# First attention step's front half moved into the last slots of a projection sweep, and V rows loaded in one transfer

## The chip, the cores and the metric

The kernel runs on one core of a Trainium2 chip. The metric is device time in microseconds of one execution, the median of several runs. A profiled execution gives the trace. Engines are named as the profile names them: PE is TensorE's matrix product, PEld its weight load, DVE is VectorE, ACT is ScalarE, POOL is GpSimd, SP is SyncE, which issues most DMAs. "SPq" and "ACTq" are the instructions with which SP and ACT issue DMAs.

## The reference

One transformer layer on 4096 tokens of width 1024, in float32: attention per token, then a routed feed-forward half. The part that matters here:

```
q, k = rope(layernorm(x) @ Wq.T + bq), rope(layernorm(x) @ Wk.T + bk)   # 16 and 8 heads of 64
v = layernorm(x) @ Wv.T + bv                                            # 8 heads of 64
feat(u) = concat(sin(R u/|u|), cos(R u/|u|)) / 8                        # random features
out[s, h] = feat(q[s, h]) @ (feat(k[s, h//2])^T v[s, h//2])             # each token by itself
x1 = x + layernorm(out @ Wo.T + bo)
```

There is no mixing between tokens: a token's 16 query heads meet its own 8 K and V heads. After that come a router (the better half of all tokens) and the feed-forward network on those tokens.

## The kernel before

**The sweeps.** Tokens stand in 8 blocks of 512. `attention_phase` first runs 128 slots g (`ALL` = 128). In each, TensorE makes one 128x512 product p_mm of 24 matmuls (`product`, L1112): 64 slots for K and V, then 64 for Q. A product lands in one of three PSUM banks. ScalarE squares it (`square`, L993), VectorE ropes it into p_stacked (`rope`, L814, four instructions), and TensorE projects it on the random features (`unit`, L1135) into p_pair_ps. Each unit e is then drained by ScalarE (`drain`, L1003), scaled by its norms on GpSimd (`scale`, L719), reduced to a fraction of a turn on VectorE (`fraction`, L829 and L831), turned into sines on ScalarE (`sine`, L1007) and stored to feat_scratch by SyncE (`store_feature`, L574). These steps lag behind the product by fixed numbers of slots: a unit of the Q sweep belongs to slot e + 2, its fraction to slot e + 7, its sine to slot e + 8 and its store to slot e + 9. Norms are summed for four tiles at a time (`norms`, L1122), rooted on ScalarE (`root`, L997), inverted on VectorE (`invert`, L822), stored to memory (L559) and read back spread over the lanes (`spread_norms`, L569).

**Weight pieces.** Weights come in 48 pieces. ScalarE loads a piece itself (`load_piece`, L969) into one of four raw buffers, makes its high half (L984), and VectorE the low half (L795). Piece i may be loaded only when the low half of piece i - 4 is done. Pieces 32 to 39 belong to slots 124 to 127, 40 to 43 to slot 128 and 44 to 47 to slot 129.

**The attention steps.** Then follow 32 steps t, four to a block, each on 128 tokens. ScalarE lays out a K tile (`lay_out`, L1046, m_kf<-m_kraw). TensorE makes scores (`scores_of`, L1164, 64 small matmuls into m_att_ps). VectorE multiplies them by a mask that keeps a token's own pairs (`mask`, L860, two instructions). TensorE makes the context (`context_of`, L1180). ScalarE and VectorE split it (`context_high`, L1034; `context_low`, L866), and TensorE multiplies it by Wo in two halves (`output`, L1196). Layer norm, residual (L743) and router score of the step before run beside it. TensorE's order in a step is: scores of t, output half 0 of t - 1, context of t, output half 1 of t - 1.

**Between the two.** The chains of the last units are not over after slot 127. Slots 128 to 136 carry them on; `tail_at(t)` puts slots 128 and 129 into step 0, 130 and 131 into step 1, and so on. Every engine works strictly in its written order:

- TensorE: slot 127, scores of step 0, slots 128 and 129, context of step 0, scores of step 1, output half 0 of step 0. Context 0 waits for the last rope and the last root.
- ScalarE: slots up to 127, K layout of step 0, slots 128 and 129, K layout of step 1, context high halves of step 0, slot 130.
- VectorE: slots up to 128, mask of step 0, slot 129, context low halves.
- SyncE: slots up to 127, the output bias, slots 128 and 129, the router's weights, Q and V of block 1 (`load_block`), the K tile of step 2, slots 130 and 131.

SyncE loads Q and V of block 0 in slot 121 and those of block 1 and later in steps 0, 4, 8 and so on. Q of a block is one DMA of 2 MB (L591, m_qf). V is 1 MB in sixteen DMAs of 64 KB, each for 8 lanes (L595, m_vg):

```
for c in range(SUBS):
    for g in range(KV_HEADS):
        first = c * HEAD + g * SUB
        sp.dma_start(vg[b][first:first + SUB, :, :], v_rows[blocks - 1 - bk, c, g]).then_inc(block_in[b], 16)
```

The PSUM banks of the steps lie over those of the sweep: scores over the two transpose banks, the context over the third product bank and the norms' bank, outputs over the two p_pair_ps banks.

Of the kernel before, what the change touches and what calls it, by code (L numbers as in the profile page):

```python
# [5 lines left out]
P = 128  # L6
# [215 lines left out]
GROUP = P // KV_HEADS  # L222


def attention_phase(nc, x, w_qkv_t, b_qk, identity, head_sums, cos_t, sin_t, features, phase, v_bias, w_o_t, own_token, o_bias,
# [7 lines left out]

    tokens, width = x.shape
# [14 lines left out]
    TAIL = UNIT_LAG + SCALE_LAG + 2  # L249
    MM_BANKS, STAGES, STACKS, SPREADS, RAWS = 3, 10, 3, 4, 4  # L250
# [18 lines left out]
    BLOCK_DMAS = 1 + SUBS * KV_HEADS  # L269
    assert SUBS == HALVES == 2 and SUB * KV_HEADS == HEAD  # L270

    with ExitStack() as ctx:
# [46 lines left out]
        vg = [sb(f"vg{b}", [P, GROUPS, HEAD]) for b in range(2)]  # L319
        qf[1] = sb("qf1", [P, Q_TILES, TOK_BLOCK])  # L320
        kf[1] = sb("kf1", [P, P // SUB, KV_HEADS, SUB])
        att = [sb(f"att{b}", [P, 2, PAIRS, PER_TILE, HEADS]) for b in range(2)]
        bo = sb("bo", [P, width])
        kraw = [sb(f"kraw{b}", [P, KV_HEADS, P]) for b in range(2)]
        kf[0] = sb("kf0", [P, P // SUB, KV_HEADS, SUB])
# [89 lines left out]
        v_rows = v_scratch.rearrange("(b n c t) (g d) -> b c g t n d", n=GROUPS, c=SUBS, t=SUB, d=HEAD)  # L415
# [106 lines left out]
        def _(sp):  # L522
# [56 lines left out]
            def load_block(bk):  # L579
# [189 lines left out]
        def _(dve):  # L769
# [63 lines left out]

            def slot(g):
# [84 lines left out]
            for g in range(ALL + 1):  # L919
                slot(g)  # L920
            dve.wait_ge(own_in, 32)
            for t in range(tiles + 2):
                if t < tiles:
                    mask(t)
# [10 lines left out]
                if t == 0:  # L935
                    slot(ALL + 1)
                if 0 < t <= tiles:
                    add_bias(t - 1, 0)
# [10 lines left out]
                if 0 < t <= tiles:  # L949
                    add_bias(t - 1, 1)  # L950
# [10 lines left out]
                if t:  # L961
                    for g in tail_at(t):
                        slot(g)

        @block.scalar
        def _(act):
# [70 lines left out]
            def lay_out(t):  # L1037
# [8 lines left out]
                nc.scalar.activation(kf[t % 2][:], kraw[t % 2][:].rearrange("p g (n t) -> p n g t", t=SUB), ACT.Copy).then_inc(k_laid, 1)  # L1046
# [5 lines left out]
            act.wait_ge(consts_in, 16 * 5)  # L1052
            for g in range(ALL):
                slot(g)
# [862 lines left out]
```

## Time and profile before

| | |
|---|---|
| median of 3 runs | 2960.17 us (2960.09 to 2963.94) |
| profiled execution | 2954.74 us |
| span of its trace | 2953.0 us |
| PE busy | 2794.6 us (95%) |
| DVE, ACT, POOL busy | 1708.4, 811.4, 480.2 us |
| last sweep product ends, first output product starts | 923.7, 957.3 us |

Times in the trace are microseconds from the span's start. An engine's idle time matters only where TensorE waits for its work. Sweeps take the first 924 us, the attention steps end near 1420, the rest is the feed-forward half, which the change doesn't touch.

### The profile page before, as it was taken

The page shows a single profiled execution, that of the slowest core. Times are in us where ns is not written, and L with a number is a line of the kernel's source. Part 1 is how long each engine was busy: PE and PEld are TensorE (multiplying, and loading weights), DVE is VectorE, ACT ScalarE, POOL GpSimd, SP SyncE. Part 2 cuts the span into 40 slices and gives each one's busy share as a digit, 9 for nine tenths or more (in the row PEclk, how much of TensorE's full clock was granted, in tenths as well). Part 3 has the DMA queues.
Part 4 walks back from the last instruction along what each step waited for, and adds up shares of the span by engine and source line. Part 5 has one row for each costly group of instructions (what it writes and reads, how often), then busy time and mean ns, then how long its engine had stood idle before and what let it go on. Part 6 is the DMA issues. An engine that isn't in the chain of part 4 may idle for free. (4 is left out here: it accounts for less than half of the span.)

```text
span 2953.0 us, 41470 instructions
## 1 busy us (share of the span) xinstructions
PE 2794.6 (95%) x15924; PEld 2190.6 (74%) x15924; DVE 1708.4 (58%) x2510; ACT 811.4 (27%) x1114; POOL 480.2 (16%) x514
## 2 busy tenths in 40 slices
PE   7999999999997999999699999999978999999995
PEld 6777776666664778877578888888866888888884
DVE  6887777777777566678444544443443444434444
ACT  3333334343344222222322112212232212122121
POOL 0222221112111344333400010000033000000003
PEclk9999999999998999999799999999999999999997
DMA  6566634445465676773421121111125111111112
GB/s 219 192 230 210 204 126 132 147 155 181 143 182 168 182 179 165 176 190 80 152 75 51 43 79 50 50 45 55 43 100 200 43 50 50 43 52 47 50 36 78
DMA packets 227140, 343.46 MB, mean 116 GB/s; under 512 B 51952, under 2 KB 118128, under 8 KB 226992
## 3 DMA queue, kind: packets, MB, share of 16 engines
q1 hardware_dynamic: 212272, 298.42, 33.5%
q0 software_dynamic: 9536, 33.58, 3.2%
q10 hardware_dynamic: 5184, 9.44, 1.0%
q8 instruction: 99, 1.62, 0.2%
q14 instruction: 49, 0.40, 0.0%
HBM read 248.67 MB, written 92.70 MB: 116 GB/s over the span
## 5 line engine op out<-in xcount | busy, mean ns | idle before, releaser
L1541 DVE TENSOR_TENSOR f_acc<-f_o_ps,f_acc 128x512 f32<-128x512 f32 x512 | 345.6, 688 | 234.7 <-PE f_o_ps L1806 234.0
L1784 PE MATMUL f_h_ps<-f_xt_hi,f_w_hi 128*128 128x512 f32 x1024 | 403.5, 394 | 11.8 <-DVE f_xt_lo L1548 11.8
L1806 PE MATMUL f_o_ps<-f_w_hi,f_h_hi 128*128 128x512 f32 x1024 | 402.0, 393 | 11.8 <-DVE f_acc L1541 10.1
L1784 PE MATMUL f_h_ps<-f_xt_hi,f_w_lo 128*128 128x512 f32 x1024 | 400.5, 391 | 0.0
L1784 PE MATMUL f_h_ps<-f_xt_lo,f_w_hi 128*128 128x512 f32 x1024 | 400.5, 391 | 0.0
L1806 PE MATMUL f_o_ps<-f_w_lo,f_h_hi 128*128 128x512 f32 x1024 | 400.4, 391 | 0.0
L1806 PE MATMUL f_o_ps<-f_w_hi,f_h_lo 128*128 128x512 f32 x1024 | 400.1, 391 | 0.0
L1654 ACT ACTIVATE f_w_hi<-f_raw 128x1024 fp32r<-128x1024 f32 x128 | 135.1, 1056 | 884.5 <-DMA f_raw<-in_w 876.6
L814 DVE SCALAR_TENSOR_TENSOR p_stacked<-p_mm,p_bias,p_cs 64x512 f32<-64x512 f32 x384 | 287.9, 750 | 137.7 <-ACT p_squares L993 88.0
L1529 DVE TENSOR_TENSOR f_w_lo<-f_raw,f_w_hi 128x1024 fp32r<-128x1024 f32 x128 | 156.3, 1221 | 335.5 <-ACT f_w_hi L1654 335.5
L719 POOL TENSOR_TENSOR p_stage<-p_stage,p_spread 128x512 f32<-128x512 f32 x128 | 170.2, 1334 | 514.9 <-DMA p_spread<-norm_scratch 485.2
L1806 PEld LDWEIGHTS f_o_ps<-f_w_hi,f_h_hi 128*128 128x128 f32 x1024 | 193.6, 189 | 54.4 <-DVE f_acc L1541 11.8
L1784 PEld LDWEIGHTS f_h_ps<-f_xt_hi,f_w_hi 128*128 128x128 f32 x1024 | 193.7, 189 | 53.1 <-issue 6.9
L1534 DVE TENSOR_TENSOR f_h_lo<-f_act_out,f_h_hi 128x512 fp32r<-128x512 f32 x128 | 92.7, 725 | 227.8 <-ACT f_h_hi L1666 226.9
L1784 PEld LDWEIGHTS f_h_ps<-f_xt_hi,f_w_lo 128*128 128x128 f32 x1024 | 193.3, 189 | 40.7
L1806 PEld LDWEIGHTS f_o_ps<-f_w_hi,f_h_lo 128*128 128x128 f32 x1024 | 193.4, 189 | 40.6
L1806 PEld LDWEIGHTS f_o_ps<-f_w_lo,f_h_hi 128*128 128x128 f32 x1024 | 193.7, 189 | 40.0
L1784 PEld LDWEIGHTS f_h_ps<-f_xt_lo,f_w_hi 128*128 128x128 f32 x1024 | 193.8, 189 | 39.5
L1112 PE MATMUL p_mm<-p_h_hi,region_a_hi 128*128 128x512 f32 x512 | 218.2, 426 | 2.1 <-DVE region_a_lo L795 2.1
L1112 PE MATMUL p_mm<-p_h_lo,region_a_hi 128*128 128x512 f32 x512 | 202.4, 395 | 0.0
L1112 PE MATMUL p_mm<-p_h_hi,region_a_lo 128*128 128x512 f32 x512 | 202.2, 395 | 0.0
L1663 ACT ACTIVATE f_act_out<-f_h_ps,f_bias 128x512 f32<-128x512 f32 x128 | 87.0, 679 | 196.6 <-PE f_h_ps L1784 195.0
(247 smaller groups left out, 4430.5 us busy)
## 6 DMA issues: line engine op xcount, KB each, us to landing
f_raw<-in_w SPq DMA_DIRECT2D x128, 512.0 KB, 3.6
p_spread<-norm_scratch SPq DMA_DIRECT2D x256, 128.0 KB, 3.7
feat_scratch<-p_stage SPq DMA_DIRECT2D x128, 256.0 KB, 2.6
p_xt<-in_x SPq DMA_DIRECT2D x32, 512.0 KB, 4.0
m_kraw<-feat_scratch SPq DMA_DIRECT2D x32, 512.0 KB, 7.8
m_qf<-feat_scratch SPq DMA_DIRECT2D x8, 2048.0 KB
m_xr<-in_x SPq DMA_DIRECT2D x32, 512.0 KB, 7.1
out_x<-m_xr SPq DMA_DIRECT2D x32, 512.0 KB, 4.4
```

The source lines that it names most:

```text
L719: nc.gpsimd.tensor_tensor(stage[e % STAGES][:], stage[e % STAGES][:], spread[e % SPREADS][:], ALU.mult).then_inc(scaled, 1)
L814: last = nc.vector.scalar_tensor_tensor(out=stacked[n % STACKS][j][c * HEAD:(c + 1) * HEAD, :], in0=mm[g % MM_BANKS][rows, :], scalar=bias ...
L1112: last = nc.tensor.matmul(bank[:], a, b, start=(k == 0 and t == 0), stop=(k == KT - 1 and t == 2))
L1529: nc.vector.tensor_tensor(lo, src, hi.bitcast(F32), ALU.subtract).then_inc(piece_l, 1)
L1534: nc.vector.tensor_tensor(h_lo[q % 2][:, f, :], act_out[f][:], h_hi[q % 2][:, f, :].bitcast(F32), ALU.subtract).then_inc(h_l, 1)
L1541: nc.vector.tensor_tensor(acc[at], o_ps[j % O_BANKS][:], acc[at], ALU.add).then_inc(added, 1)
L1654: nc.scalar.activation(hi, src, ACT.Copy).then_inc(piece_h, 1)
L1663: nc.scalar.activation(act_out[f][:], h_ps[q % 2][f][:], ACT.Gelu_apprx_tanh, bias=bias[:, bass.ds(c * FT + f, 1)]).then_inc(gelu_done, 1)
L1784: last = nc.tensor.matmul(h_ps[b][f][:], a, w, start=(k == 0 and t == 0), stop=(k == KT - 1 and t == 2))
L1806: last = nc.tensor.matmul(o_ps[j % O_BANKS][:], a, b, start=(f == 0 and t == 0), stop=(f == FT - 1 and t == 2))
```

## The change

**V.** The lanes of a V block are numbered (token in its group, head) and no longer (half, head, token in its half). With that the sixteen DMAs become one over 128 lanes; each run in memory is 256 B as before. The K layout and the table own_token follow the new numbering: the layout's innermost step in its source is now a K head apart, its output stays dense.

**Step 0.** TensorE makes the scores of step 0 at the end of slot 125 and its context at the end of slot 127. ScalarE's first K layout follows its slot 124, VectorE's first mask its slot 126. The context's banks are dealt anew, so that it lies on the banks of products 125 and 126, and it waits for the rope before the last. Slot 128 follows on TensorE, slot 129 after the scores of step 1. On VectorE and ScalarE the two slots 128 and 129 become a written list, `late_slots`. SyncE's and GpSimd's order stays as it was, apart from the V loads.

```diff
-    BLOCK_DMAS = 1 + SUBS * KV_HEADS
+    BLOCK_DMAS = 2
+    FIRST_SCORES, FIRST_MASK = ALL - 3, ALL - 2
...
-        kf[1] = sb("kf1", [P, P // SUB, KV_HEADS, SUB])
+        kf[1] = sb("kf1", [P, P // SUB, SUB, KV_HEADS])
...
         att_ps = [ps(f"att_ps{r}", [P, 4 * P]) for r in range(2)]
+        ctx_ps = [ps(f"ctx_ps{b}", [P, 4 * P]) for b in range(2)]
         route_ps = ps("route_ps", [P, 4 * P])
-        ps("past_mm", [P, 4 * P])
-        ctx_ps = [ps(f"ctx_ps{b}", [P, 4 * P]) for b in range(2)]
+        ps("past_norms", [P, 4 * P])
...
-        v_rows = v_scratch.rearrange("(b n c t) (g d) -> b c g t n d", n=GROUPS, c=SUBS, t=SUB, d=HEAD)
+        v_rows = v_scratch.rearrange("(b n t) (g d) -> b (t g) n d", n=GROUPS, t=GROUP, d=HEAD)
...
-                for c in range(SUBS):
-                    for g in range(KV_HEADS):
-                        first = c * HEAD + g * SUB
-                        sp.dma_start(vg[b][first:first + SUB, :, :], v_rows[blocks - 1 - bk, c, g]).then_inc(block_in[b], 16)
+                sp.dma_start(vg[b][:], v_rows[blocks - 1 - bk]).then_inc(block_in[b], 16)
...
+            def late_slots():                       # VectorE
+                rope(ALL - 1, QK - 1)
+                dve.wait_ge(p_done, units_through(QK - 2))
+                for c in range(SUBS):
+                    context_low(0, c)
+                for i in pieces_at(ALL):
+                    low_piece(i)
+                mask(1)
+                for i in pieces_at(ALL + 1):
+                    low_piece(i)
+                for g in (ALL, ALL + 1):
+                    for e in units_at(g - SCALE_LAG):
+                        fraction(e)
+                invert(batch_at(ALL))
...
-            for g in range(ALL + 1):
+            for g in range(ALL):
                 slot(g)
-            dve.wait_ge(own_in, 32)
-            for t in range(tiles + 2):
-                if t < tiles:
+                if g == FIRST_MASK:
+                    dve.wait_ge(own_in, 32)
+                    mask(0)
+            late_slots()
+            for t in range(1, tiles + 2):
+                if 1 < t < tiles:
                     mask(t)
...
-                nc.scalar.activation(kf[t % 2][:], kraw[t % 2][:].rearrange("p g (n t) -> p n g t", t=SUB), ACT.Copy).then_inc(k_laid, 1)
+                nc.scalar.activation(kf[t % 2][:], kraw[t % 2][:].rearrange("p g (n t) -> p n t g", t=SUB), ACT.Copy).then_inc(k_laid, 1)
...
+            def late_slots():                       # ScalarE
+                for i in loads_at(ALL):
+                    load_piece(i)
+                square(ALL - 1, QK - 1)
+                for c in range(SUBS):
+                    context_high(0, c)
+                lay_out(1)
+                for e in units_at(ALL - 1):
+                    drain(e)
+                for i in pieces_at(ALL):
+                    high_piece(i)
+                for i in loads_at(ALL + 1):
+                    load_piece(i)
+                for e in units_at(ALL):
+                    drain(e)
+                root(batch_at(ALL))
+                for i in pieces_at(ALL + 1):
+                    high_piece(i)
+                for g in (ALL, ALL + 1):
+                    for e in units_at(g - SCALE_LAG - 1):
+                        sine(e)
             for g in range(ALL):
                 slot(g)
-            lay_out(0)
-            for t in range(tiles + 2):
+                if g == FIRST_SCORES - 1:
+                    lay_out(0)
+            late_slots()
+            for t in range(1, tiles + 2):
...
                 for e in units_at(g):                # TensorE, slot(g)
                     unit(e)
+                if g == FIRST_SCORES:
+                    scores_of(0)
+                if g == ALL - 1:
+                    context_of(0)
...
                 if t == 0:
-                    pe.wait_ge(roped, QK)
-                    pe.wait_ge(rooted, BATCHES)
+                    pe.wait_ge(roped, QK - 1)
...
-            for t in range(tiles + 1):
+            slot(ALL)
+            for t in range(1, tiles + 1):
                 if t < tiles:
                     scores_of(t)
-                if t == 0:
-                    for g in tail_at(t):
-                        slot(g)
+                if t == 1:
+                    slot(ALL + 1)
```

## Rows read from the trace of the kernel before

**Rows 1.** The page's first line.

```profile
span 2953.0 us, 41470 instructions
```

**Rows 2.** Stretches: length, busy us (PE, PEld, DVE, ACT, POOL), clock, DMA share, GB/s.

```profile
923.70:957.30 33.60, 12.49 (x212) 6.61 (x212) 26.62 (x36) 17.61 (x27) 5.59 (x4) 0.63 0.68 218
...
1048.40:1318.10 269.70, 269.70 (x3453) 216.31 (x3451) 183.29 (x326) 63.87 (x78) 106.64 (x120) 1.00 0.70 174
```

**Rows 3.** PE's timeline in the seam: start, length, instruction, idle before it.

```profile
932.41 1.98 PE L1164 MATMUL m_att_ps<-m_qf,m_kf 64*64 64x64 f32 x64 [6.75 <-ACT m_kf L1046]
...
947.18 1.99 PE L1180 MATMUL m_ctx_ps<-m_att,m_vg 64*64 64x64 f32 x64 [4.93 <-ACT p_inverse L997]
955.40 1.99 PE L1164 MATMUL m_att_ps<-m_qf,m_kf 64*64 64x64 f32 x64 [6.23 <-ACT m_kf L1046]
...
964.08 1.16 PE L1180 MATMUL m_ctx_ps<-m_att,m_vg 64*64 64x64 f32 x64
```

**Rows 4.** PE's timeline, 1038 to 1047.

```profile
1044.61 1.98 PE L1180 MATMUL m_ctx_ps<-m_att,m_vg 64*64 64x64 f32 x64 [6.23 <-DVE m_att L860]
```

**Rows 5.** SyncE's queue, 840 to 892.

```profile
871.91 18.63 SPq L595 DMA_DIRECT2D m_vg<-v_scratch  x16
```

**Rows 6.** SyncE's queue, 890 to 985.

```profile
942.30 0.38 SPq L591 DMA_DIRECT2D m_qf<-feat_scratch  x1
...
963.81 0.53 SPq L605 DMA_DIRECT2D m_kraw<-feat_scratch  x1
```

**Rows 7.** VectorE's timeline, 890 to 985.

```profile
901.64 0.49 DVE L829 TENSOR_SCALAR p_spread<-p_stage,p_phases 128x512 f32<-128x512 f32 x1 [9.09 <-POOL p_stage L719]
...
918.95 1.29 DVE L795 TENSOR_TENSOR region_a_lo<-p_raw,region_a_hi 128x512 fp32r<-128x512 f32 x2
...
929.28 3.04 DVE L814 SCALAR_TENSOR_TENSOR p_stacked<-p_mm,p_bias,p_cs 64x512 f32<-64x512 f32 x4 [1.24 <-issue]
```

**Rows 8.** VectorE's groups, 890 to 960: busy us, mean ns, idle before.

```profile
L795 DVE TENSOR_TENSOR region_a_lo<-p_raw,region_a_hi 128x512 fp32r<-128x512 f32 x8 | 7.3, 953 | 0.0
...
L795 DVE TENSOR_TENSOR region_b_lo<-p_raw,region_b_hi 128x512 fp32r<-128x512 f32 x8 | 5.0, 682 | 0.0
L831 DVE SCALAR_TENSOR_TENSOR p_stage<-p_spread,p_stage 128x512 f32<-128x512 f32 x7 | 4.8, 692 | 0.2
L860 DVE TENSOR_TENSOR m_att<-m_att_ps,m_own 128x512 f32<-128x512 f32 x4 | 3.9, 1046 | 0.4 <-PE m_att_ps L1164 0.4
...
L866 DVE SCALAR_TENSOR_TENSOR m_ctx_lo<-m_ctx_ps,m_ctx_hi 128x512 fp32r<-128x512 f32 x2 | 1.3, 686 | 2.5 <-ACT m_ctx_hi L1034 2.5
```

**Rows 9.** ScalarE's timeline, 890 to 985.

```profile
939.10 0.71 ACT L1007 ACTIVATE p_stage<-p_stage,p_phases 128x512 f32<-128x512 f32 x1
...
951.65 0.63 ACT L984 ACTIVATE region_b_hi<-p_raw 128x512 fp32r<-128x512 f32 x1 [0.81 <-DMA p_raw<-in_w_o_t]
952.29 1.28 ACT L1007 ACT_TABLE_LOAD   x1
...
968.88 1.06 ACT L1046 ACTIVATE m_kf<-m_kraw 128x1024 f32<-128x1024 f32 x1 [11.56 <-DMA m_kraw<-feat_scratch]
```

**Rows 10.** DMA issues by line: count, KB each, median us to landing.

```profile
p_raw<-in_w_o_t ACTq DMA_DIRECT2D x16, 256.0 KB, 4.5
```

**Rows 11.** Two stretches of block 2's load, columns as in rows 2.

```profile
1017.00:1020.00 3.00, 3.00 (x73) 2.36 (x72) 1.93 (x8) 0.00 (x0) 0.89 (x3) 1.00 1.02 352
1023.00:1029.00 6.00, 6.00 (x86) 4.79 (x85) 2.67 (x4) 1.33 (x3) 0.00 (x0) 1.00 0.59 109
```

**Rows 12.** SyncE's queue, the pieces that touch 1023 to 1029.9.

```profile
1021.37 8.62 SPq L595 DMA_DIRECT2D m_vg<-v_scratch  x12
```

**Rows 13.** SyncE's queue, 978 to 1032.

```profile
1012.79 1.45 SPq L591 DMA_DIRECT2D m_qf<-feat_scratch  x1
...
1030.09 1.21 SPq L614 DMA_DIRECT2D m_xr<-in_x  x2
```

**Rows 14.** GpSimd's timeline, 1020 to 1060.

```profile
1035.60 2.41 POOL L743 TENSOR_TENSOR m_xr<-m_xr,m_y 128x1024 f32<-128x1024 f32 x1 [14.59 <-DMA m_xr<-in_x]
```

More of the change, by code:

```diff
@@ L318, in attention_phase @@
         qf[0] = sb("qf0", [P, Q_TILES, TOK_BLOCK])
-        vg = [sb(f"vg{b}", [P, GROUPS, HEAD]) for b in range(2)]
+        vg = [sb("vg0", [P, GROUPS, HEAD])]
+        att = [sb(f"att{b}", [P, 2, PAIRS, PER_TILE, HEADS]) for b in range(2)]
         qf[1] = sb("qf1", [P, Q_TILES, TOK_BLOCK])
-        kf[1] = sb("kf1", [P, P // SUB, KV_HEADS, SUB])
-        att = [sb(f"att{b}", [P, 2, PAIRS, PER_TILE, HEADS]) for b in range(2)]
+        vg.append(sb("vg1", [P, GROUPS, HEAD]))
+        kf[1] = sb("kf1", [P, P // SUB, SUB, KV_HEADS])
         bo = sb("bo", [P, width])
         kraw = [sb(f"kraw{b}", [P, KV_HEADS, P]) for b in range(2)]
-        kf[0] = sb("kf0", [P, P // SUB, KV_HEADS, SUB])
+        kf[0] = sb("kf0", [P, P // SUB, SUB, KV_HEADS])
         ctx_hi, ctx_lo = [None] * 2, [None] * 2
@@ L934, in _ @@
                     sure_route.hot(dve, 0)
-                if t == 0:
-                    slot(ALL + 1)
-                if 0 < t <= tiles:
+                if t <= tiles:
                     add_bias(t - 1, 0)
@@ L948, in _ @@
                     sure_route.choose(dve, route_rank, route_over)
-                if 0 < t <= tiles:
+                if t <= tiles:
                     add_bias(t - 1, 1)
@@ L960, in _ @@
                     nc.vector.tensor_copy(first_kept[:, SURE_AT:tiles], sure_route.sel[:])
-                if t:
-                    for g in tail_at(t):
-                        slot(g)
+                for g in tail_at(t):
+                    slot(g)
         @block.scalar
@@ L1052, in _ @@
             act.wait_ge(consts_in, 16 * 5)
+            def late_slots():
[19 more added lines that the diff above has]
+                        sine(e)
             for g in range(ALL):
                 slot(g)
-            lay_out(0)
-            for t in range(tiles + 2):
+                if g == FIRST_SCORES - 1:
+                    lay_out(0)
+            late_slots()
+            for t in range(1, tiles + 2):
                 tail = tail_at(t)
-                for g in tail if t == 0 else tail[:1]:
+                for g in tail[:1]:
                     slot(g)
@@ L1066, in _ @@
                         context_high(t, c)
-                if t:
-                    for g in tail[1:]:
-                        slot(g)
+                for g in tail[1:]:
+                    slot(g)
         @block.tensor
@@ L1202, in _ @@
                 slot(g)
-            for t in range(tiles + 1):
+            slot(ALL)
+            for t in range(1, tiles + 1):
                 if t < tiles:
                     scores_of(t)
-                if t == 0:
-                    for g in tail_at(t):
-                        slot(g)
+                if t == 1:
+                    slot(ALL + 1)
                 r = 2 * (t - FIRST_ROUND)
-                if t:
-                    output(t - 1, 0)
+                output(t - 1, 0)
                 if 0 <= r < Router.ROUNDS:
@@ L1217, in _ @@
                     context_of(t)
-                if t:
-                    output(t - 1, 1)
+                output(t - 1, 1)
                 if 0 <= r < Router.ROUNDS:
@@ L1846, in shape_constants @@
         "phase": np.tile(np.repeat(np.array([[0.0, 0.0], [0.25, 0.25 * TURN]], f32), HEAD // 2, axis=0), (P // HEAD, 1)),
-        "own_token": np.tile(np.eye(GROUP // 2, dtype=f32), (2 * KV_HEADS, 1)),
+        "own_token": np.tile(np.repeat(np.eye(GROUP // 2, dtype=f32), KV_HEADS, axis=0), (2, 1)),
         "order_masks": np.stack([earlier, same, same & (row[:, None] < row[None, :]), np.ones((P, P), bool)], 1).astype(f32),
```

## The prediction

> **What bounds the kernel now.** The page's own time comes first [rows 1]: the sum below is made against this execution, 2954.74 us, of which 1.7 lie outside its span of 2953.0. Then the stretches around the seam between the Q sweep and the attention steps [rows 2]. From 1048.4 to 1318.1 TensorE is busy for all of 269.7 us: nothing that another engine gains there can shorten the run. From 923.7 (last product) to 957.3 (first output product of step 0) it is busy for 12.5 of 33.6 us, at a granted clock of 0.63. So the reader should look for time in the seam, and in the few steps between it and 1048.
>
> TensorE's timeline names the waits in the seam [rows 3]: 6.75 us for the first K layout, then for roots and squares, 4.93 before the first context step, 6.23 for the second K layout. One more hole lies later, 6.23 us before the context at 1044.61, and that step took 1.98 us where the one at 964.08 took 1.16 [rows 3, 4].
>
> Next SyncE's queue, since V is loaded there. Block 0's sixteen V pieces hold it from 871.91 for 18.63 us; only then, from 890.5, can the norms of the batch behind it be stored [rows 5]. VectorE pays: its fraction at 901.64 came 9.09 us late, behind GpSimd, which had no norms [rows 7]. VectorE and ScalarE never make this up before the sweep ends, because ScalarE's load of a weight piece waits for VectorE's low half of an earlier piece, and the square behind that load feeds the next rope. That is why the seam is so long. At 942.30 the queue issues block 1's Q, then sixteen V pieces, and at 963.81 the K tile of step 2; ScalarE waits 11.56 us for that tile, until 968.88 [rows 6, 9]. This last wait matters most below. It is off the path today only because TensorE is itself late.
>
> **Part 1, V in one transfer.** In block 2, after Q has landed, twelve pieces took 8.62 us, 0.72 each, so sixteen take 11.5 [rows 12]. The DMA engines were 0.59 busy then, and 1.02 while Q moved [rows 11]. The bytes and the 256-byte runs stay the same. The upper bound for one transfer is 11.5 us (nothing gained); the lower one is the Q stretch's 352 GB/s, 3 us for 1 MB [rows 11]. I take the same packets on fully busy engines: 11.5 x 0.59 / 1.02 = 6.6 us, a saving s of 4.9 us per block. Why fully busy: a piece writes 8 lanes, the new transfer 128, as the Q load does.
>
> The rows show 0.59 for pieces of eight lanes. The Trainium skill ("DMA: Bandwidth & Descriptors", section "Why a DMA increments its semaphore by 16 and not by 1") says a transfer is split over the largest number of engines, at most 16, that divides the slowest dimension: 8 for a piece, 16 for the whole, by which an estimate is 5.8 us in place of 6.6. The same page of the Trainium skill, section "Specifications", speaks against a large gain: it asks for 512 B or more for line rate, and these runs stay at 256 B; by that alone V would stay nearer to 11.5.
>
> Where s counts: (a) block 0's norms, so VectorE's stall of 9.09 becomes 4.2; (b) the K tile of step 2, behind block 1's V; (c) block 2. There the x tile issued at 1030.09 behind V reaches GpSimd at 1035.60 after 14.59 us of waiting, VectorE's in-order queue holds the next mask behind that, and TensorE's hole of 6.23 follows [rows 4, 13, 14]. With s it becomes 1.3. The clock need not fall, which it did there (1.98 against 1.16 us: 0.8). Together (c) gives -4.9 - 0.8 = -5.7 us. Blocks 3 to 7 give nothing: TensorE has no hole there [rows 2].
>
> **Part 2, step 0 moved into the sweep.** Scores after product 125, mask after VectorE's slot 126, context after product 127. The work is the same; TensorE's order alone would take out most of the waits of [rows 3]. The first K layout goes behind ScalarE's slot 124, whose last sine waits for VectorE's fraction of 901.64 [rows 7]; product 125 ends two slots of 6.8 us before 923.7, near 910, and the scores come after it, so no wait is added there. The mask, 1.95 us [rows 8], now stands between VectorE's low halves of slot 126 and its rope of slot 127, in the lagging chain. But the larger cost is in `late_slots`: the sines of units 120 and 121, which stood in ScalarE's slots 128 and 129, now stand behind the last four weight pieces. SyncE is in order: slot 129 stores unit 120, and block 1's Q, V and the K tile of step 2 are queued behind that store. So the chain to follow is: low halves of pieces 34, 35 -> ... -> sine of 120 -> Q -> V -> K tile 2 -> scores of step 2.
>
> Before, those low halves end at 920.24 and that sine at 939.81 [rows 7, 9], 19.6 us. After, from 920.24 - 4.9 = 915.3, with durations of [rows 7, 8, 9, 10]:
> - slot 126: hop over ScalarE's load and square 1.24, rope 3.04, fraction 0.49 + 0.69 = 1.2, two low halves 1.9, mask 1.95: 924.6
> - slot 127: rope 3.04, fraction 1.2, two low halves 1.9: 930.8
> - late: hop 1.24, rope 3.04, two context lows 1.3, four low halves 2.5: 938.9
> - the last of pieces 44 to 47 can only now be loaded: 4.5 to landing, high half 0.6, table load 1.28, sine 0.7: 946.0.
>
> That is 30.7 us and an end 6.2 later than before, in spite of s. Q is issued at 942.30 + 6.2 = 948.5. From Q's issue to the next issue behind V block 2 took 17.3 us [rows 13] and block 1 21.5 [rows 6]; block 1 shared its DMA engines with the four weight pieces, which are now in before Q starts, so I take 17.3. With s off and 5.07 from the K issue to the layout [rows 6, 9]: 948.5 + 17.3 - 4.9 + 5.1 = 966.0, against 968.88: -2.9. The bounds are 960.6 (VectorE's stall in the sweep gone altogether, 4.2 more; each pair of low halves at 1.3, as at 918.95) and 970.2 (Q and V in 21.5 less s).
>
> What TensorE does meanwhile: its first output product needs unit 126 drained, behind the last weight load: near 940 in place of 957.4. The second needs unit 127 drained, now behind the sine of 121: 946.0 + 0.7 + 0.6, and it takes at most the 6.7 us of the first one, from 957.4 to 964.1 [rows 3], so it ends near 954. Then TensorE waits some 13 us for the scores of step 2, which need the K layout at 966.0 + 1.05. So 17 us won at the front of the seam shrink to 2.9 at its end. What follows (mask 2, norms of the last batch, step 3) hangs on the same K tile and the same queue, and shifts by the same 2.9. The slow clock after the idle stretch costs what it costs today at 957.3.
>
> **Edits costed at nothing.** K's layout reads with a stride; if it doubled from 1.05 us ScalarE, busy for 63.87 of 269.7 us [rows 2], would still hide it; in the seam it would cost 1 us. PSUM banks, SBUF order and the mask's table change no instruction's size.
>
> **Sum.** -2.9 - 5.7 = -8.6 us: 2954.74 becomes 2946.1. The runs shown have a median of 2960.17, 5.4 above the profiled one; on their scale the forecast is 2951.6.
>
> **The rivals.**
> 1. Slower: V in one transfer takes as long as its pieces. For: the runs stay at 256 B, and 0.59 could be what such runs allow. The Trainium skill's 512 B ("DMA: Bandwidth & Descriptors", "Specifications") stands on this side. Against: eight lanes a piece, and the full share in the Q stretch. With s in it, the K tile moves by 6.9 - 2s and block 2 by -s - 0.8. At s = 0 (the clock term gone too) this is 6.9 slower, 2967.1; it turns at s = 2.0 to 2.3, a V transfer of about 9.3 us.
> 2. The norms of block 0 gain nothing, as they must still pass Q and V on the same queue: then (a) fails and the K tile comes 2.0 later than today: -3.7, 2956.5. For: what they feed came only at 901.64 today, long after their store was issued. Against: what lies ahead of them is shorter by s.
> 3. The whole front gain holds, because the K tile is not late (the sine lands earlier, or TensorE's scores of step 2 don't need it so soon): another 13 us, 2938.6. The queue order speaks against it.
> 4. The move does nothing because ScalarE still lays out K late: the layout needs only its slot 124, done well before 910, so this is nearly excluded.
>
> **Numbers.** Chances: forecast 0.56 (its own range 2944 to 2956), rival 1 0.16, rival 2 0.18, rival 3 0.06, others 0.04. A measurement here tells about 0.2%, 5.9 us, from no change: the bound is 2954.3 and 2966.1. The forecast lies below it in nine cases of ten, rival 3 and a third of rival 2 too: faster 0.64. Rival 1 lies at the upper bound and counts as slower with what stands beside it, 0.16; the rest, 0.20, is the same. The range of 2942 to 2962 leaves out rival 3 and most of rival 1.
>
> **What would show it.** Right: one V row per block in SyncE's timeline, DMA share near 1 behind Q, the fraction of slot 123 at 897 in place of 901.64; first context near 928, no wait for a K layout before it; the sine of unit 120 at 946 and Q at 948.5; a wait of some 13 us before the scores of step 2, near 967; the hole at 1044.61 under 2 us. Wrong: a V transfer over 9 us; Q issued before 944 or after 952; a new hole in the sweep at products 126 or 127; a hole in the blocks after 1048.

## The result and the profile after

The changed kernel took 2945.54 us (median of 5 runs, 2943.9 to 2951.49), the kernel before 2960.09 beside it on the same chip. The ratio is 0.9961, with a 95% interval of 0.9947 to 0.9976: 7 to 16 us faster. By the medians it is 14.6 us, where the forecast had 8.6. The profiled execution took 2945.2 us against 2954.74 [rows 1], 9.5 us less: the kernel before was profiled some 5 us under its median, the changed kernel close to its own.

The page's first line after:

```profile
span 2943.4 us, 41359 instructions
```

The same stretch of the seam, and the dense stretch, which now begins at 1042.8 (columns as in [rows 2]):

```profile
923.70:957.30 33.60, 22.87 (x271) 14.34 (x269) 23.19 (x32) 15.55 (x23) 3.86 (x3) 0.90 0.59 187
1042.80:1312.00 269.20, 269.14 (x3449) 215.51 (x3448) 182.10 (x323) 84.94 (x78) 106.80 (x120) 1.00 0.68 178
```

TensorE is busy for 22.87 of these 33.6 us, where it was 12.49. Most of what is won here is lost again a little later, as TensorE's timeline shows (this answers to [rows 3, 4]):

```profile
927.00 1.16 PE L1223 MATMUL m_ctx_ps<-m_att,m_vg 64*64 64x64 f32 x64
...
933.69 1.16 PE L1208 MATMUL m_att_ps<-m_qf,m_kf 64*64 64x64 f32 x64
...
938.71 0.47 PE L1239 MATMUL m_y_ps<-region_a_hi,m_ctx_hi 128*128 128x512 f32 x1 [2.85 <-ACT p_stage L1019]
...
965.46 1.99 PE L1208 MATMUL m_att_ps<-m_qf,m_kf 64*64 64x64 f32 x64 [13.68 <-ACT m_kf L1062]
...
991.22 1.68 PE L1223 MATMUL m_ctx_ps<-m_att,m_vg 64*64 64x64 f32 x64 [2.69 <-DVE m_att L876]
...
1037.43 1.98 PE L1223 MATMUL m_ctx_ps<-m_att,m_vg 64*64 64x64 f32 x64 [3.81 <-DVE m_att L876]
```

The first context comes at 927.00 in place of 947.18, the first output 18.6 us earlier than before. Then TensorE stands for 13.68 us in one piece, waiting for the K layout of step 2. Of 18.6 us, 5.4 are left when the scores of step 2 start. The hole of block 2 is still there, with 3.81 us where it had 6.23, and the context behind it again took 1.98 us.

SyncE's queue at the three loads (answers to [rows 5, 6, 13]):

```profile
872.76 0.38 SPq L594 DMA_DIRECT2D m_qf<-feat_scratch  x1
873.35 0.77 SPq L595 DMA_DIRECT2D m_vg<-v_scratch  x1
...
885.30 1.16 SPq L562 DMA_DIRECT2D norm_scratch<-p_inverse  x4
...
947.07 0.38 SPq L594 DMA_DIRECT2D m_qf<-feat_scratch  x1
947.65 1.70 SPq L595 DMA_DIRECT2D m_vg<-v_scratch  x1
949.40 9.64 SPq L605 DMA_DIRECT2D m_kraw<-feat_scratch  x1
...
1008.04 0.37 SPq L594 DMA_DIRECT2D m_qf<-feat_scratch  x1
1008.63 1.81 SPq L595 DMA_DIRECT2D m_vg<-v_scratch  x1
1010.54 11.07 SPq L614 DMA_DIRECT2D m_xr<-in_x  x2
```

V is one row per block. But the instruction behind it in blocks 1 and 2, which only issues a smaller transfer, now holds the queue for 9.64 and 11.07 us: a large part of the queue time of the sixteen pieces has passed to whatever stands next. The norms of block 0 are stored at 885.30; before, V's pieces held the queue until 890.5 [rows 5].

What VectorE, ScalarE and GpSimd make of it (answers to [rows 7], [rows 9] and [rows 14], in this order):

```profile
893.85 0.48 DVE L829 TENSOR_SCALAR p_spread<-p_stage,p_phases 128x512 f32<-128x512 f32 x1
```

```profile
899.97 2.08 ACT L1062 ACTIVATE m_kf<-m_kraw 128x1024 f32<-128x1024 f32 x1
...
943.87 1.54 ACT L1023 ACTIVATE p_stage<-p_stage,p_phases 128x512 f32<-128x512 f32 x2
...
963.39 1.92 ACT L1062 ACTIVATE m_kf<-m_kraw 128x1024 f32<-128x1024 f32 x1 [16.86 <-DMA m_kraw<-feat_scratch]
```

```profile
1028.43 2.41 POOL L743 TENSOR_TENSOR m_xr<-m_xr,m_y 128x1024 f32<-128x1024 f32 x1 [12.16 <-DMA m_xr<-in_x]
```

VectorE's stall of 9.09 us is gone altogether. The first of the two sines at 943.87, unit 120, ends near 944.6, and Q follows at 947.07. The K layout of step 2 starts at 963.39, after 16.86 us of waiting for its tile. Every K layout takes about 2.0 us where it took 1.06.

The page's DMA part after: all packets, and issues with KB and median us to landing:

```profile
DMA packets 201667, 343.45 MB, mean 117 GB/s; under 512 B 18288, under 2 KB 92656, under 8 KB 201520
...
m_qf<-feat_scratch SPq DMA_DIRECT2D x8, 2048.0 KB, 11.0
...
m_vg<-v_scratch SPq DMA_DIRECT2D x8, 0.2 KB, 15.0
```

V is issued 0.6 us after Q and lands 15.0 - 11.0 = 4.0 later from its own issue: 4.6 us behind Q by these medians of eight blocks (by each DMA's own landing 4.2, 4.7 and 7.3 in blocks 0, 1 and 2). The packets tell how. Eight blocks of V are 8 MB, 32768 runs of 256 B. In the trace of the kernel before, 32896 packets have 256 B and 32768 have 1024 B; in the changed kernel's, 128 and 40960. So 32768 packets of 256 B have become 8192 of 1024 B: four runs travel in one packet.

### The profile page after: what moved, and what is told of

Same layout as the page of the kernel before. It is cut to its first block and busy times, and to the rows that moved or that the text cites. A ratio compares the mean times of both kernels' runs of the same rounds, so it can differ in the third digit from the quotient of the medians.

```text
span 2943.4 us, 41359 instructions
## 1 busy us (share of the span) xinstructions
PE 2791.4 (95%) x15924; PEld 2188.9 (74%) x15924; DVE 1704.1 (58%) x2510; ACT 843.0 (29%) x1114; POOL 480.5 (16%) x514
## 5 line engine op out<-in xcount | busy, mean ns | idle before, releaser
L1825 PEld LDWEIGHTS f_h_ps<-f_xt_lo,f_w_hi 128*128 128x128 f32 x1024 | 193.7, 189 | 39.4
```

Source lines behind the costliest of these rows:

```text
L1825: last = nc.tensor.matmul(h_ps[b][f][:], a, w, start=(k == 0 and t == 0), stop=(k == KT - 1 and t == 2))
```

## The experiments

All are timed against the kernel before on the same chip. "Scores 2" and "scores 12" are the starts of these steps' scores in TensorE's timeline, counted from the end of product 127, so that what happens earlier in the sweep doesn't count; step 12 lies behind the last hole. These columns are of one profiled execution each, which can lie well off the median: 2958.85 us for the move alone, 2927.86 for the earlier sine.

| kernel | median us | ratio, 95% interval | product 127 ends | scores 2 | scores 12 |
|---|---|---|---|---|---|
| before | 2960.09 | 1 | 923.69 | 47.2 | 197.4 |
| changed | 2945.54 | 0.9961 [0.9947, 0.9976] | 926.06 | 39.4 | 188.6 |
| V alone | 2940.43 | 0.9944 [0.9926, 0.9963] | 923.52 | 39.9 | 182.6 |
| move alone | 2969.74 | 1.0037 [1.0022, 1.0052] | 926.38 | 50.4 | 198.3 |
| sine 120 earlier | 2938.58 | 0.9938 [0.9921, 0.9954] | 922.07 | 30.6 | 176.3 |
| x first | 2942.18 | 0.9947 [0.9930, 0.9963] | 925.04 | 38.8 | 178.4 |
| both of these | 2933.85 | 0.9922 [0.9903, 0.9941] | 923.13 | 30.5 | 173.9 |
| V alone, x first | 2940.38 | 0.9937 [0.9919, 0.9955] | 929.00 | 40.1 | 176.9 |
| V in 8 pieces | 2952.66 (one) | - | 924.44 | 44.4 | 192.1 |
| K layout read densely | 2938.20 (one) | - | 928.82 | 38.9 | 180.4 |
| K tile first | 2946.20 | 0.9957 [0.9941, 0.9973] | 926.16 | 29.9 | 183.1 |
| block 1 late | 2945.49 | 0.9953 [0.9937, 0.9969] | 925.63 | 30.3 | 182.9 |
| all three | 2941.13 | 0.9939 [0.9924, 0.9954] | 924.17 | 26.5 | 180.9 |
| V alone, x first, block 1 late | 2939.33 | 0.9930 [0.9917, 0.9943] | 922.53 | 39.2 | 179.1 |

The kernel before had medians of 2957.85, 2956.53 and 2957.18 us beside the three groups of experiments: rows three to six; "both" to the K layout; the last four.

**V alone.** The kernel before with the single V transfer and its numbering, nothing of step 0 moved.

```diff
...
-                for c in range(SUBS):
-                    for g in range(KV_HEADS):
-                        first = c * HEAD + g * SUB
-                        sp.dma_start(vg[b][first:first + SUB, :, :], v_rows[blocks - 1 - bk, c, g]).then_inc(block_in[b], 16)
+                sp.dma_start(vg[b][:], v_rows[blocks - 1 - bk]).then_inc(block_in[b], 16)
...
```

> The kernel before, with V of a block in one transfer (and the lane numbering that goes with it) and nothing moved. Theory A (the one transfer carries the gain: it frees the queue for the norms, and so VectorE's and ScalarE's lag at the end of the sweep): the fraction of slot 123 comes near 894 without its wait of 9.09 us, everything in the seam comes some 5.6 us earlier (first output product near 952, as the low halves of pieces 34 and 35 came 5.6 earlier in the changed kernel), the K tile of step 2 is laid out before 962 and TensorE does not wait for it; block 2's hole shrinks by 2 to 3. In all -7 to -9 us against the kernel before, nearly all of the change's gain. Theory B (the move carries it): the seam stays at 957, only block 2 gains, -2 to -3 us.

```profile
938.87 1.99 PE L1177 MATMUL m_ctx_ps<-m_att,m_vg 64*64 64x64 f32 x64 [4.30 <-ACT p_inverse L994]
947.86 1.98 PE L1161 MATMUL m_att_ps<-m_qf,m_kf 64*64 64x64 f32 x64 [7.00 <-ACT m_kf L1043]
...
963.40 1.16 PE L1161 MATMUL m_att_ps<-m_qf,m_kf 64*64 64x64 f32 x64
```

TensorE's timeline keeps the old waits at the front of the seam, but the scores of step 2 at 963.40 wait for nothing. Sine 120 is not held back, Q is issued at 935.48, and scores 2 lie as far behind product 127 as in the changed kernel. The transfer alone gives the whole gain: 17.4 us by the medians, where 7 to 9 were expected. What sets the two kernels apart comes behind scores 2. The changed kernel stood for 13.68 us before them, and from 966 to 976 its granted clock is 0.74; here nothing stood, and it is 1.00. From scores 2 to scores 4 the changed kernel takes 34.1 us, this one 28.0.

**Move alone.** The changed kernel with V in sixteen transfers of 8 lanes.

```diff
-    BLOCK_DMAS = 2
+    BLOCK_DMAS = 1 + P // 8
...
-                sp.dma_start(vg[b][:], v_rows[blocks - 1 - bk]).then_inc(block_in[b], 16)
+                for first in range(0, P, 8):
+                    sp.dma_start(vg[b][first:first + 8], v_rows[blocks - 1 - bk, first:first + 8]).then_inc(block_in[b], 16)
```

> The changed kernel with V again in sixteen pieces of eight lanes (in the new numbering), so the move alone. Theory A (the move alone makes the K tile of step 2 later, since block 1's Q and V wait behind the sine of unit 120): VectorE's wait near 901 is back, that sine ends near 951, Q is issued near 953, the K layout of step 2 begins near 975, TensorE waits over 20 us for it, block 2's hole is back at 6; 5 to 8 us slower than the kernel before. Theory B (the front of the seam is what counts): still 5 us or more faster than before.

VectorE's fraction and TensorE's scores of step 2:

```profile
900.70 0.49 DVE L830 TENSOR_SCALAR p_spread<-p_stage,p_phases 128x512 f32<-128x512 f32 x1 [6.57 <-POOL p_stage L720]
```

```profile
976.76 1.99 PE L1209 MATMUL m_att_ps<-m_qf,m_kf 64*64 64x64 f32 x64 [21.85 <-ACT m_kf L1063]
```

The stall in the sweep is back, Q is issued at 950.21, and the wait in the seam is 21.85 us. The interval lies wholly above 1: the move by itself costs time. The lanes are numbered anew here too, and V's packets are again of 256 B (32896 in the trace): it is the single transfer and not the numbering that makes them larger.

**Sine 120 earlier.** The changed kernel with that sine at the head of ScalarE's `late_slots`.

```diff
             def late_slots():                       # ScalarE
+                for e in units_at(ALL - SCALE_LAG - 1):
+                    sine(e)
                 for i in loads_at(ALL):
...
-                for g in (ALL, ALL + 1):
-                    for e in units_at(g - SCALE_LAG - 1):
-                        sine(e)
+                for e in units_at(ALL - SCALE_LAG):
+                    sine(e)
```

> The changed kernel with the sine of unit 120 at the head of ScalarE's late list (its fraction is done by then) instead of behind the last four weight pieces. Theory A (the K tile of step 2 is late because SyncE's store of unit 120 holds Q, V and K back): that store goes out near 930 in place of 944.6, Q near 932, the K layout of step 2 begins near 950, the wait of 13.7 us before the scores of step 2 is gone or under 3; a further -8 to -13 us against the changed kernel. Theory B (the K tile is late by the DMA engines' own work, or the norms of the last batch bind next): Q is issued earlier but the gain is under 4 us.

```profile
952.70 1.16 PE L1209 MATMUL m_att_ps<-m_qf,m_kf 64*64 64x64 f32 x64
...
979.53 1.92 PE L1224 MATMUL m_ctx_ps<-m_att,m_vg 64*64 64x64 f32 x64 [5.11 <-DVE m_att L876]
```

Q goes out at 927.96, and the scores of step 2 at 952.70 wait for nothing. So the late sine was what held them. By the medians the gain is 7.0 us, under the 8 to 13 expected, and the intervals just overlap. The hole before the context of step 3 has grown to 5.11 us (2.69 in the changed kernel). The norms of the last batch do not wait on the queue behind Q, V and the K tile, whose issue was through at 944.63. They are stored at 950.52, as soon as VectorE has inverted them at 950.49:

```profile
950.52 1.15 SPq L562 DMA_DIRECT2D norm_scratch<-p_inverse  x4
```

The inversion stands behind the low halves of the last four weight pieces, and these pieces landed 6.7 to 8.1 us after their issue, where it was 2.7 to 3.7 in the changed kernel. Q and V now move at the same time; that they slow the pieces is likely and was not tried by itself. GpSimd has the spread norms of a last unit only at 966.07, and the router score and the mask of step 3 stand behind that.

**x first.** The changed kernel with the x tiles of a step issued before a block's Q and V.

```diff
-                if t % TILES == 0 and 0 < t < tiles - TILES:
-                    load_block(t // TILES + 1)
...
                 if 3 <= t and t - 3 + XR < tiles:
                     load_x(t - 3 + XR)
+                if t % TILES == 0 and 0 < t < tiles - TILES:
+                    load_block(t // TILES + 1)
```

> The changed kernel with the x tiles of a step issued before a block's Q and V instead of behind them. Theory A (block 2's remaining hole of 3.8 us is the x tile of step 3 waiting behind Q and V on SyncE's queue): GpSimd's wait of 12.2 us for it is gone, the context at 1037.4 has no hole before it and runs at full clock; -4 to -6 us against the changed kernel. Theory B (something else, such as ScalarE's K layout that now takes 2.0 us, holds that step): the hole stays, within 1 us of the changed kernel.

```profile
963.82 1.99 PE L1208 MATMUL m_att_ps<-m_qf,m_kf 64*64 64x64 f32 x64 [12.68 <-ACT m_kf L1062]
...
1028.68 1.16 PE L1223 MATMUL m_ctx_ps<-m_att,m_vg 64*64 64x64 f32 x64
```

Block 2's hole is gone, and its context runs in 1.16 us; the wait in the seam stays. The x tile behind V was the cause there. The gain on the changed kernel, 3.4 us by the medians, is under the 4 to 6 expected, and the intervals overlap.

**V in 8 pieces.** The changed kernel with 16 lanes a transfer.

```diff
-    BLOCK_DMAS = 2
+    BLOCK_DMAS = 1 + P // 16
...
-                sp.dma_start(vg[b][:], v_rows[blocks - 1 - bk]).then_inc(block_in[b], 16)
+                for first in range(0, P, 16):
+                    sp.dma_start(vg[b][first:first + 16], v_rows[blocks - 1 - bk, first:first + 16]).then_inc(block_in[b], 16)
```

> The changed kernel with V in 8 transfers of 16 lanes in place of one of 128. Theory A (what counted was that a transfer of 8 lanes keeps about half of the 16 DMA engines busy): 16 lanes are enough, DMA share 0.9 or more behind Q, V of block 2 in 5 to 8 us, no stall of VectorE near 900 and a time within 4 us of the changed kernel. Rival B (what counted is the packet: 1024 bytes in the single transfer, 256 in the pieces of 8 lanes): the packets under 512 B stay near 52,000, the share stays at 0.6 to 0.8 and V takes 9 us or more. The packet count tells whether the two can be told apart.

Windows with almost nothing but V in flight (columns as in [rows 2]), first of the pieces, then of the changed kernel:

```profile
1019.00:1024.00 5.00, 5.00 (x82) 3.98 (x81) 2.67 (x4) 1.09 (x2) 0.00 (x0) 1.00 1.05 117
879.00:885.00 6.00, 6.00 (x26) 3.97 (x26) 5.88 (x6) 3.23 (x5) 0.00 (x0) 1.00 1.06 147
```

```profile
880.00:884.00 4.00, 4.00 (x18) 2.42 (x16) 3.93 (x4) 2.63 (x3) 0.00 (x0) 1.00 1.11 263
```

The pieces' packets and VectorE's fraction:

```profile
DMA packets 227140, 343.46 MB, mean 116 GB/s; under 512 B 51952, under 2 KB 118128, under 8 KB 226992
```

```profile
896.37 0.49 DVE L830 TENSOR_SCALAR p_spread<-p_stage,p_phases 128x512 f32<-128x512 f32 x1 [4.17 <-POOL p_stage L720]
```

Neither theory holds alone. With 16 lanes the DMA engines are as full as in the changed kernel, 1.05 against 0.59 for pieces of 8 lanes [rows 11], but they move 117 to 147 GB/s, where the single transfer moves 263. Full engines with small packets are worth a part (the queue is held for 13.58 us in block 0, not 18.63), and VectorE's stall is 4.17. The rest is the packet: V's packets took 20 ns in the middle in the kernel before and 34 here, both of 256 B, and 76 in the changed kernel for four times the bytes. The Trainium skill ("DMA: Bandwidth & Descriptors", section "Specifications") asks for 512 B or more for line rate: these windows agree, though the kernel's runs in memory have 256 B in both.

**K layout read densely.** The changed kernel with the same layout walked through the source in dense runs and written with a stride.

```diff
-                nc.scalar.activation(kf[t % 2][:], kraw[t % 2][:].rearrange("p g (n t) -> p n t g", t=SUB), ACT.Copy).then_inc(k_laid, 1)
+                nc.scalar.activation(kf[t % 2][:].rearrange("p n t g -> p g n t"), kraw[t % 2][:].rearrange("p g (n t) -> p g n t", t=SUB), ACT.Copy).then_inc(k_laid, 1)
```

> The changed kernel with ScalarE's K layout running through its source in dense runs and writing its output with a stride, in place of reading with a stride and writing densely; the same numbers end in the same places. Theory A (the strided read doubled the layout from 1.04 to 2.07 us): the layout falls to 1.3 us or less, in all 32 steps. Rival B (any strided side costs the same): it stays at 1.8 to 2.2 us. By either the time of the kernel stays within 3 us, as 1 us of the layout lies on the path once, in the seam.

```profile
965.49 2.03 ACT L1062 ACTIVATE m_kf<-m_kraw 128x1024 f32<-128x1024 f32 x1 [16.88 <-DMA m_kraw<-feat_scratch]
```

The layout stays at 2.0 to 2.4 us. Rival B holds: a stride on the written side costs as much as one on the read side. The one run took 2938.2 us, which tells nothing at this size. Its trace matters for block 2, below.

**Both.** The earlier sine and x first together, the two diffs above.

> The changed kernel with two edits together: the sine of unit 120 at the head of ScalarE's late slots, and a block's x tiles issued before its Q and V. Theory A (the late sine costs the K tile of step 2 and the x tile behind V costs block 2; two separate places): the two gains add, 3 to 7 us and about 3 us, so 2935 +- 4 us, 6 to 10 us under the changed kernel; no hole before the scores of step 2 and none in block 2, while a hole of about 5 us before the context of step 3 stays. Rival B (the seam's gain is given back in block 2, or the x tile order in it): no better than the earlier sine alone, 2938.6 +- 2 us.

```profile
953.62 1.16 PE L1209 MATMUL m_att_ps<-m_qf,m_kf 64*64 64x64 f32 x64
...
978.83 1.99 PE L1224 MATMUL m_ctx_ps<-m_att,m_vg 64*64 64x64 f32 x64 [3.56 <-DVE m_att L876]
```

By the medians the gains add: 11.7 us under the changed kernel, 7.0 and 3.4 one by one. (By scores 12 it is 14.7, with 12.3 and 10.2 one by one, each of a single execution.) At 2933.85 us this is the fastest version run, with an interval clear of the changed kernel's.

**V alone, x first.** The two diffs on the kernel before.

> The kernel before with V in one transfer and its lane numbering, nothing of step 0 moved, and a block's x tiles issued before its Q and V. Theory A (the move of step 0 adds little to the transfer once the queue order is right): the hole of block 2 is gone, 3 to 5 us under the same kernel without that order, 2936.5 +- 4 us, and within 4 us of the changed kernel with both edits. Rival B (the move is worth its 10 us of idle TensorE in the seam once Q is issued early): the changed kernel with both edits is 5 us or more faster than this one.

The median hardly moved against V alone (2940.38 and 2940.43, in different groups), though scores 12 lie 5.6 us nearer; its sweep ended at 929.00. "Both" is 6.5 us faster by the medians, as rival B has it, but the intervals overlap, and by scores 12 the move is worth 3.0 us here. What it is worth stays open between the two.

**K tile first.** The changed kernel with the K tile of step 2 issued ahead of block 1's Q and V.

```diff
                     load_router()
-                    load_block(1)
                 if t + 2 < tiles:
                     load_k(t + 2)
+                if t == 0:
+                    load_block(1)
```

> The changed kernel with one order on SyncE altered: the K tile of step 2 is issued ahead of block 1's Q and V and not behind them. Theory A (TensorE's wait of 13.7 us before the scores of step 2 is the place of the K tile in the queue, and nothing else): the wait falls to 4 us or less, the scores of step 2 start some 28 to 32 us after the end of product 127 in place of 39.4. The norms of the last batch still stand behind Q and V, so a hole of 4 to 8 us opens before the context of step 2 or 3, and the time is 3 to 9 us under the changed kernel, 2940 +- 4 us. Rival B (the scores of step 2 come late for another reason, such as the mask or the sines): the wait stays over 10 us and the time within 3 us.

SyncE's queue, then TensorE's scores of step 2 and context of step 2:

```profile
952.25 9.18 SPq L577 DMA_DIRECT2D feat_scratch<-p_stage  x1
961.48 1.18 SPq L562 DMA_DIRECT2D norm_scratch<-p_inverse  x4
```

```profile
956.04 1.60 PE L1209 MATMUL m_att_ps<-m_qf,m_kf 64*64 64x64 f32 x64 [2.68 <-ACT m_kf L1063]
...
972.24 1.99 PE L1224 MATMUL m_ctx_ps<-m_att,m_vg 64*64 64x64 f32 x64 [7.68 <-DVE m_att L877]
```

The wait for the K layout falls to 2.68 us as theory A said, but the time doesn't: 2946.2. Now the store of a feature holds the queue for 9.18 us, the norms behind it come late, and 7.68 us are lost before the context of the same step. I had expected this hole and still a gain of 3 to 9 us, which the runs don't show.

**Block 1 late.** The changed kernel with block 1's Q and V at the end of SyncE's step 1.

```diff
                     load_router()
-                    load_block(1)
...
                     load_x(t - 3 + XR)
+                if t == 1:
+                    load_block(1)
```

> The changed kernel with block 1's Q and V issued at the end of SyncE's step 1, behind the K tiles of steps 2 and 3 and the stores of the last norms. Theory A (K tile and norms both suffer only from standing behind Q and V): the scores of step 2 start some 28 to 32 us after product 127, no hole over 3 us before the contexts of steps 2 and 3, Q and V land by 975 ahead of step 4, 8 to 14 us under the changed kernel, 2934 +- 4 us. Rival B (the transfer only moves and the wait with it): a new hole of 8 us or more before the scores of step 4, no gain.

SyncE, GpSimd and TensorE:

```profile
961.05 10.96 SPq L577 DMA_DIRECT2D feat_scratch<-p_stage  x1
972.12 1.12 SPq L572 DMA_DIRECT2D p_spread<-norm_scratch  x2
```

```profile
976.60 1.29 POOL L720 TENSOR_TENSOR p_stage<-p_stage,p_spread 128x512 f32<-128x512 f32 x1 [13.79 <-DMA p_spread<-norm_scratch]
```

```profile
955.96 1.98 PE L1209 MATMUL m_att_ps<-m_qf,m_kf 64*64 64x64 f32 x64 [3.19 <-ACT m_kf L1063]
...
990.01 1.99 PE L1224 MATMUL m_ctx_ps<-m_att,m_vg 64*64 64x64 f32 x64 [12.22 <-DVE m_att L877]
```

Theory A falls. The wait only moved, as rival B has it, though not to step 4: it stands before the context of step 3. The spread norms of a last unit are issued at 972.12 behind Q and V. GpSimd waits 13.79 us for them, the router score and the mask of step 3 stand behind that in VectorE's order, and TensorE loses 12.22 us. The Trainium skill ("DMA: Bandwidth & Descriptors", section "Queues, rings and completion order") says that each DMA engine takes a queue's descriptors in their order: these rows agree, as the spread norms come at 976.60 and V, issued at 958.99, landed 15.5 us later, at 974.5. Most of the wait was spent before that, while the issue of the store ahead of them held SyncE for 10.96 us.

**All three.** The earlier sine, x first and block 1 late.

> The changed kernel with the earlier sine of unit 120, the x tiles ahead of a block's Q and V, and block 1's Q and V at the end of SyncE's step 1. Theory A (three separate places on the queue): the best of all, 2928 +- 4 us; seam without a hole over 4 us, block 2 without one. Rival B (the earlier sine is worth nothing once Q and V no longer stand ahead of the K tile): within 3 us of the kernel with the two first edits, 2933.85 us.

```profile
950.68 1.16 PE L1210 MATMUL m_att_ps<-m_qf,m_kf 64*64 64x64 f32 x64
...
987.89 1.99 PE L1225 MATMUL m_ctx_ps<-m_att,m_vg 64*64 64x64 f32 x64 [15.58 <-DVE m_att L877]
```

Theory A falls again. The scores of step 2 come earliest of all, and a single hole of 15.58 us follows. The median is 7.3 us above "both", in another group and with overlapping intervals, so rival B has not come either. The earlier sine let Q and V be issued early, and this edit undoes that.

**V alone, x first, block 1 late.**

> The kernel before with V in one transfer, x tiles ahead of a block's Q and V, and block 1's Q and V at the end of SyncE's step 1; nothing of step 0 moved. Theory A (without the move TensorE idles 13 us or more before the first context and the scores of step 1, which no queue order of Q and V touches, so the move is worth its seam once nothing takes it back): 2937 +- 4 us, and the kernel with all three edits on the changed one is 5 us or more faster. Rival B (the move is worth nothing in any order): within 3 us of it.

```profile
946.02 1.99 PE L1162 MATMUL m_att_ps<-m_qf,m_kf 64*64 64x64 f32 x64 [6.14 <-ACT m_kf L1044]
...
984.53 1.72 PE L1178 MATMUL m_ctx_ps<-m_att,m_vg 64*64 64x64 f32 x64 [2.34 <-DVE m_att L858]
```

As theory A has it, the waits before the first context and the scores of step 1 don't care for the order of Q and V. But the kernel with all three edits is no faster than this one: with block 1 late, no worth of the move shows (2941.13 against 2939.33).

## Why the prediction held, and where it didn't

**The seam's mechanism was right.** Named beforehand, and found: the first context near 928 (927.00) without a wait for a K layout, the first output near 940 (938.71), the sine of unit 120 at 946 (944.6), Q at 948.5 (947.07), a wait of some 13 us (13.68) before the scores of step 2. That the earlier work on TensorE is given back there because the sine stands behind the last weight pieces was argued from the order; moving that one sine showed it. The signs that would have spoken against it, Q before 944 or holes at products 126 and 127, didn't come.

**The V transfer: full engines were right, the packets and the saving were not.** The step was: "The bytes and the 256-byte runs stay the same [...] I take the same packets on fully busy engines", 6.6 us, and so "a saving s of 4.9 us per block". The engines were full (1.11), but the packets did not stay the same. The 6.6 us come near what V's packets took from first to last, 6.4, 5.7 and 8.8 us in blocks 0, 1 and 2. The term that was mis-sized is the saving: 11.5 us for the pieces had been read in block 2 and used for every block. By the packet records, V's last packet came 24.1, 24.2 and 19.8 us after Q's issue in these blocks before, and 13.8, 13.9 and 16.8 after. That saves 10.3, 10.3 and 3.0 us, not 4.9 each.

In block 0 VectorE's stall therefore went to nothing, where 4.2 us were to be left. In block 1 the forecast had 17.3 - 4.9 = 12.4 us from Q's issue to the K tile's, having put aside 4.2 us of the old 21.5, and that issue was through 12.0 us after Q's. So the K layout of step 2 came at 963.39, 2.6 us earlier than forecast and within its bounds.

The pieces of 16 lanes are what the step described, full engines with small packets: VectorE's stall of 4.17 there is the 4.2 of step (a), and scores 2 came 2.8 us nearer to product 127, where the forecast has the K tile gain 2.9. In block 2 the likeness ends, with a hole of 7.18 us. Rival 1, V no faster, is refuted for the whole transfer; its reason, small packets, is what slows the pieces.

**Block 2 missed in the changed kernel's trace.** "With s it becomes 1.3. The clock need not fall": the hole was 3.81 us and the context again took 1.98. From Q's issue to GpSimd's addition it took 20.4 us (1008.04 to 1028.43) where it had been 22.8 (1012.79 to 1035.60) [rows 13, 14], so 2.4 of the 4.9 us were saved. V landed 17.6 us after its issue here. But block 2 has the same order in five other kernels with one V transfer. In four of them (the earlier sine, the K tile first, block 1 late, the K layout read densely) V landed after 14.4 to 14.7 us, the addition came 18.1 to 18.4 us after Q's issue, the hole was 1.53 to 1.77 us and the context took 1.16, much as the step has it. This is the K layout read densely:

```profile
1034.45 1.16 PE L1223 MATMUL m_ctx_ps<-m_att,m_vg 64*64 64x64 f32 x64 [1.64 <-DVE m_att L876]
```

V alone is like the changed kernel (17.3 us, and a hole of 4.25). So the term holds in some executions and not in others; why V lands some 3 us later in two of six stays open. That the tile's place behind V is the cause of the hole, "x first" showed.

**Between the two a hole was passed over.** The prediction lets everything behind scores 2 shift with the K tile. But the kernel before stood again before the context of step 3:

```profile
995.94 1.16 PE L1180 MATMUL m_ctx_ps<-m_att,m_vg 64*64 64x64 f32 x64 [3.50 <-DVE m_att L860]
```

It is 2.69 us in the changed kernel. With the slower clock behind the longer wait, the 5.4 us at scores 2 are 4.8 at scores 4.

**So the sum came out near in part by luck.** In the trace the scores of step 4 start 4.8 us earlier than before (999.56 for 1004.32) and those of step 7 6.5 (1046.66 for 1053.14). The seam gave -4.8 for -2.9 and block 2 -1.7 for -5.7: -6.5 for -8.6, by two opposite errors. The profiled executions differ by 9.5; the other 3 us lie behind step 12, where the kernels do the same and the profiled runs spread (298.4 to 302.1 us from scores 12 to the end of the attention steps). What more there is between the medians, 14.6 us, these two traces do not show.

**The rivals.** Rival 2 (the norms of block 0 gain nothing) is refuted by the fraction at 893.85 without a wait. Rival 4 (a late first K layout) is refuted at 899.97 and 927.00. Rival 3 (the whole front gain holds) was rightly put last for this kernel, on account of the queue; with the earlier sine the scores of step 2 do come 8.8 us nearer to product 127, and 2938.58 us is the 2938.6 that it was priced at, which is chance: the kernel before took 2957.85 there and other holes were left. The forecast's own terms said what the parts do alone, and there it came near: the move +6.9 (measured 2969.74 against 2957.85, +11.9, interval +6.5 to +15.4), V with nothing moved -2 x 4.9 - 5.7 = -15.5 (-17.4, interval -21.9 to -10.9).

**The K layout** doubled, as the costed-at-nothing paragraph allowed: ScalarE's busy time in the dense stretch rose from 63.87 to 84.94 us, and TensorE is still busy for 269.14 of 269.20.

## What to carry over

Work that is moved forward on the bounding engine gains only as far as the next in-order queue that feeds it. Before moving it, list what each other queue issues next and which of the moved instructions that waits for, and follow it to the next wait. A large load on a queue of small ones costs whatever stands behind it, so the question is not how to get one victim out of its way (the next in line takes its place) but how early the large load can be issued.

## Seen of the hardware and not expected

- The same 256-byte runs went as 256-byte packets in transfers of 8 and 16 lanes and as packets of 1024 B in one over 128 lanes: 109 GB/s at a DMA share of 0.59 [rows 11], 117 to 147 at 1.05, 263 at 1.11.
- The DMA issued next behind Q and a single V transfer held SyncE for 9.18 to 15.30 us in the rows of the changed kernel, of the K tile first, of block 1 late and of the earlier sine, though it moved far less itself (512 KB at most, behind 3 MB).
- A ScalarE copy of 128x1024 floats took 1.9 to 2.4 us with a stride on either side, 1.06 with its innermost run dense on both.
